# Holding back units of keys, queries and values into the first pairs of the last element, and signalling the scaling per half

### Which function is being tuned?

```python
kv = context @ w_kv                      # 256 rows of context per element, 16 heads of 64
k, v = jnp.split(kv, 2, axis=-1)
q = _split_heads(x @ w_q)
dots = jnp.einsum('bhid,bhjd->bhij', q, k) * scale
attn = jax.nn.softmax(dots, axis=-1)
out = jnp.einsum('bhij,bhjd->bhid', attn, v)
out = jax.nn.relu(out @ w_out1) @ w_out2 # then a layer norm, residual, layer norm
...
gates, expert_idx = jax.lax.top_k(probs, K)   # routing of each row to two experts
```

### What does the change do?

In the last element (n = 3), k3 and q3 are no longer made at the end of element 2, nor v1 and v3 before pair 0. They are made one each after the scores in pairs 0 to 3: k3, q3, v1, v3. The maximum of pair 1 moves behind the other end units on VectorE. GpSimd's scaling of a pair goes half of the rows by half, in all elements, and each half is signalled by itself. The loads of the experts' first weights wait for v3 as before, and now stand ahead of the store of element 2 and the load of the residual of element 3; the second weights come after those.

```diff
@@ -908,21 +908,31 @@
 
     AHEAD_AT = {PAIRS - 4: "c", PAIRS - 3: "k0", PAIRS - 2: "k1", PAIRS - 1: "k2"}
 
+    HELD_AT = {0: "k3", 1: "q3", 2: "v1", 3: "v3"}
+
     def ahead(n, p):
         return AHEAD_AT.get(p) if n < B - 1 else None
 
+    def held(n, p):
+        return HELD_AT.get(p) if n == B - 1 else None
+
+    def first_values(n):
+        return [0, 2] if n == B - 1 else [0, 1, 2, 3]
+
     def routed(n, p):
         return ROUTED_AT.get(p) if n > 0 else None
 
     def start_units(n):
-        units = [f"v{u}" for u in range(4)] + ["t0,0", "t0,1"]
+        units = [f"v{u}" for u in first_values(n)] + ["t0,0", "t0,1", held(n, 0)]
         for p in range(1, PAIRS):
-            units += [f"t{p},0", f"t{p},1", ahead(n, p), f"o{p - 1}" if p < PAIRS - 1 else None, routed(n, p)]
+            units += [f"t{p},0", f"t{p},1", ahead(n, p) or held(n, p), f"o{p - 1}" if p < PAIRS - 1 else None, routed(n, p)]
         return [u for u in units if u]
 
     def end_units(n):
         heads = [f"o{PAIRS - 2}", f"o{PAIRS - 1}"]
-        return heads + (["k3", "x", "h", "q0", "z", "q1", "q2", "q3"] if n < B - 1 else ["h", "z"])
+        if n == B - 1:
+            return heads + ["h", "z"]
+        return heads + [u for u in ["k3", "x", "h", "q0", "z", "q1", "q2", "q3"] if n < B - 2 or u not in HELD_AT.values()]
 
     ORDER = [(None, u) for u in INPUTS]
     for n in range(B):
@@ -1052,12 +1062,12 @@
                 inputs(i + 2, i)
                 store(i)
                 residual(i + 1)
+            sp.wait_ge(unit_ready, number(B - 1, "v3") + 1)
+            sp.wait_ge(router.bias_stored, 16 * 2 * router.PARTS)
+            experts.load(sp, 0, 1)
             store(B - 2)
             residual(B - 1)
-
-            sp.wait_ge(unit_ready, number(B - 1, "v3") + 1)
-            sp.wait_ge(router.bias_stored, 16 * 2 * router.PARTS)
-            experts.load(sp)
+            experts.load(sp, 1, 2)
             sp.wait_ge(*heads_done)
             experts.load_biases(sp)
             store(B - 1)
@@ -1091,14 +1101,14 @@
             for i in range(B):
 
                 for p in range(PAIRS):
-                    for j in range(2):
-                        for tt in range(TT):
+                    for tt in range(TT):
+                        for j in range(2):
                             if j == 0 and tt == 0:
                                 pool.wait_ge(recip_made, i * PAIRS + p + 2)
                                 pool.sem_inc(pool_gate, 1)
                             e = E[:, p % 4, j, tt, :]
                             ins = nc.gpsimd.tensor_scalar(e, e, recip[:, p % 4, j, tt:tt + 1], 1.0, ALU.mult, ALU.mult)
-                    ins.then_inc(normal, 1)
+                        ins.then_inc(normal, 1)
                 if i > 0:
                     copy_rows(i - 1)
                     dispatch(i - 1)
@@ -1189,12 +1199,13 @@
                 score_pair(e, 0)
                 keys_or_queries(n, "q2")
                 score_pair(e, 1)
-                keys_or_queries(n, "q3")
+                if e < B - 1:
+                    keys_or_queries(n, "q3")
 
             def probabilities_transposed(n, p):
 
-                pe.wait_ge(normal, n * PAIRS + p + 2)
                 for tt in range(TT):
+                    pe.wait_ge(normal, (n * PAIRS + p) * TT + tt + 2)
                     to = bank(n, f"t{p},{tt}")
                     for j in range(2):
                         for st in range(TT):
@@ -1282,19 +1293,27 @@
 
             def step(n):
                 last = n == B - 1
-                for u in range(4):
+                for u in first_values(n):
                     values(n, u)
-                    if u == 1:
+                    if u == first_values(n)[len(first_values(n)) // 2 - 1]:
                         score_pair(n, 2)
                 for p in range(PAIRS):
                     probabilities_transposed(n, p)
                     if p + 3 < PAIRS:
+                        if last and p == 3:
+                            drained(n, "q3")
                         score_pair(n, p + 3)
+                    if held(n, p) in ("v1", "v3"):
+                        values(n, int(held(n, p)[1]))
+                    elif held(n, p):
+                        keys_or_queries(n, held(n, p))
                     if ahead(n, p) == "c":
                         transposed(n, "c", c_in, c_loaded)
                     elif ahead(n, p):
                         drained(n, "c")
                         keys_or_queries(n, ahead(n, p))
+                    if last and p == 5:
+                        drained(n, "v3")
                     if p >= 1:
                         weigh_values(n, p - 1)
                     if routed(n, p):
@@ -1304,7 +1323,8 @@
                     project_heads(n)
                     project_out(n)
                     return
-                keys_or_queries(n, "k3")
+                if n < B - 2:
+                    keys_or_queries(n, "k3")
                 transposed(n, "x", x_in, x_loaded)
                 project_heads(n)
                 drained(n, "x")
@@ -1379,17 +1399,19 @@
                 last = n == B - 1
                 exponentials(n, 0)
                 copy_unit(n, "v0")
-                copy_unit(n, "v1")
+                if not last:
+                    copy_unit(n, "v1")
                 exponentials(n, 1)
                 copy_unit(n, "v2")
-                copy_unit(n, "v3")
+                if not last:
+                    copy_unit(n, "v3")
                 for p in range(PAIRS):
                     copy_unit(n, f"t{p},0")
                     copy_unit(n, f"t{p},1")
                     if p + 2 < PAIRS:
                         exponentials(n, p + 2)
-                    if ahead(n, p):
-                        copy_unit(n, ahead(n, p))
+                    if ahead(n, p) or held(n, p):
+                        copy_unit(n, ahead(n, p) or held(n, p))
                     if 1 <= p < PAIRS - 1:
                         copy_unit(n, f"o{p - 1}")
                         if routed(n, p):
@@ -1694,6 +1718,8 @@
                         route_weights(n - 1)
                     if unit in ("q2", "q3"):
                         maxima(n + 1, int(unit[1]) - 2)
+                if n == B - 2:
+                    maxima(n + 1, 1)
                 if not last:
                     normalise(n)
 
@@ -1890,8 +1916,9 @@
                                           bounds_check=self.shared.blocks * P - 1,
                                           oob_is_err=False).then_inc(self.xb_loaded[position % self.XB], 16)
 
-    def load(self, sp):
-        for n, (src, to) in enumerate(self.pieces):
+    def load(self, sp, first, last):
+        for n in range(first * self.NE, last * self.NE):
+            src, to = self.pieces[n]
             sp.dma_start(to, src).then_inc(self.loaded[n // self.together], 16)
 
     def round_piece(self, act, e):
```

### Where does the old version spend its time?

How to read it: one execution, slowest core, us unless ns; L and a number is a source line. 1 busy time by engine, 2 the same in 40 slices (tenths; PEclk the granted TensorE clock), 3 DMA queues, 4 the chain that set the end, 5 groups by cost and what they waited for, 6 DMA issues and landing times.

```text
span 493.9 us, 8174 instructions; the slowest of 8 cores (488.1 to 493.9 us)
## 1 busy us (share of the span) xinstructions
PE 414.3 (84%) x2678; PEld 329.0 (67%) x2678; DVE 326.1 (66%) x840; ACT 205.3 (42%) x545; POOL 164.3 (33%) x276
## 2 busy tenths in 40 slices
PE   4398989887699999999999899985678799999800
PEld 3266667655677788767987688753566688788700
DVE  0959897976577647787488928787848255433344
ACT  4323334424268823873178524776112122222003
POOL 5300202010305501545034521545814555454302
PEclk9789998999799999999999999987959999999955
DMA  6862272524210001101010010797101213321052
GB/s 181 220 149 76 76 171 70 133 74 129 58 44 2 1 4 43 44 24 45 22 44 2 3 43 2 220 320 229 55 26 44 78 59 109 97 64 52 2 170 85
DMA packets 36484, 40.35 MB, mean 82 GB/s; under 512 B 4979, under 2 KB 31862, under 8 KB 36441
## 3 DMA queue, kind: packets, MB, share of 16 engines
q1 hardware_dynamic: 33468, 32.46, 23.4%
q0 software_dynamic: 2976, 7.38, 4.7%
HBM read 25.60 MB, written 11.47 MB: 75 GB/s over the span
## 4 chain that ended last, share of the span: by engine, by line
PE 50%; DVE 15%; DMA 4%; ACT 4%; POOL 3%; issue 3%; another core or an unknown queue 1%; SPq 0%; POOLq 0%; ACTq 0%; DVEq 0%
PE c_ring L61 6%; PE e_yps L68 6%; PE c_ring L63 5%; PE c_ring L62 5%; PE c_score L1179 4%; PE c_ring L1214 3%; PE c_ring L1202 3%; DVE c_top L1438 2%; PE e_hps L61 2%; PE e_hps L62 2%; PE e_hps L63 2%; PE e_tps L2074 2%; ACT c_E L1365 2%; POOL e_xb L1888 1%
## 5 line engine op out<-in xcount | busy, mean ns | idle before, releaser
L1100 POOL TENSOR_SCALAR c_E<-c_E,c_recip 128x256 f32<-128x256 f32 x128 | 59.0, 479 | 76.6 <-DVE c_recip L1444 76.6
L1365 ACT ACTIVATE c_E<-c_score,c_bias 128x256 f32<-128x256 f32 x128 | 58.9, 482 | 0.0
L68 PE MATMUL e_yps<-e_w,e_hT 128*128 x184 | 43.5, 379 | 0.0
L1202 PE MATMUL c_ring<-s_ident,c_E 128*128 128x128 f32 x256 | 36.7, 284 | 6.3 <-POOL c_E L1100 4.8
L1438 DVE TENSOR_REDUCE c_top<-c_score 128x4 f32<-128x1024 f32 x32 | 39.0, 1220 | 3.4 <-PE c_score L1179 3.1
L1202 PEld LDWEIGHTS c_ring<-s_ident,c_E 128*128 128x128 f32 x256 | 28.6, 144 | 15.9 <-POOL c_E L1100 10.8
L1214 PE MATMUL c_ring<-c_PT,c_V 128*64 128x256 f32 x256 | 35.7, 405 | 3.9 <-issue 3.5
L2002 POOL DMA_INDIRECT expert_shares<-e_y_sb,e_xb x23 | 24.5, 1067 | 39.9 <-DVE e_y_sb L2191 36.3
L68 PEld LDWEIGHTS e_yps<-e_w,e_hT 128*128 128x128 f32 x184 | 33.2, 190 | 3.9
L462 PE MATMUL g_grp<-g_level_x,g_level_k 128*128 128x256 f32 x128 | 29.8, 381 | 2.0 <-issue 1.1
L2184 DVE COPY e_hT<-e_tps 128x512 f32<-128x512 f32 x23 | 15.9, 689 | 22.2 <-PE e_tps L2074 19.3
(11 more groups left out here) (265 smaller groups left out, 1164.6 us busy)
## 6 DMA issues: line engine op xcount, KB each, us to landing
e_w_raw<-in_L_ffn_w_dram SPq DMA_DIRECT2D x8, 512.0 KB, 10.2
e_w<-in_L_ffn_w_dram SPq DMA_DIRECT2D x8, 512.0 KB, 13.6
dispatched_rows<-s_unfilled SPq DMA_DIRECT2D x1, 3036.0 KB, 15.4
c_wkv_raw<-in_L_xattn_w_kv_dram SPq DMA_DIRECT2D x4, 512.0 KB, 6.5
e_share<-expert_shares SPq DMA_DIRECT2D x8, 256.0 KB, 5.9
g_level_x<-g_level_q SPq DMA_DIRECT2D x16, 96.0 KB, 2.3
g_x_in<-in_x_dram SPq DMA_DIRECT2D x4, 256.0 KB, 8.5
g_base_x<-g_base_f SPq DMA_DIRECT2D x16, 64.0 KB, 2.0
```

The source lines that it names most:

```text
L68: return nc.tensor.matmul(out, w, m, start=first, stop=last, skip_group_check=True)
L1100: ins = nc.gpsimd.tensor_scalar(e, e, recip[:, p % 4, j, tt:tt + 1], 1.0, ALU.mult, ALU.mult)
L1202: mm = nc.tensor.transpose(to[:, m * P:m * P + P], E[:, p % 4, j, tt, st * P:st * P + P], ident[:])
L1365: ins = nc.scalar.activation(E[:, p % 4, j, tt, :], score[:, 2 * (p % 2) + j, tt, :], ACT.Exp, bias=bias[:, p % 4, j, tt:tt + 1], scale=SCALE,
```

### How long did it take before?

| what | value |
|---|---|
| time, median of 3 runs | 496.79 us (496.65 to 496.82) |
| the profiled execution's own time | 495.65 us |
| its span on the slowest core | 493.9 us |
| TensorE busy | 414.3 us (84%) |
| VectorE busy | 326.1 us (66%) |
| ScalarE busy | 205.3 us (42%) |
| GpSimd busy | 164.3 us (33%) |
| chain that ended last, shares | TensorE 50%, VectorE 15%, DMA 4%, ScalarE 4%, GpSimd 3% |

### What happened to the run time?

Slower: a run takes 1.3% more time than it did.

The changed kernel takes 503.19 us (median of 6 runs), the kernel before 496.81 us in the same comparison: slower, ratio 1.0128, 95% interval 1.0113 to 1.0143, so 5.6 to 7.1 us.

The account below looks back on a forecast made before the run. TensorE was taken to bind first where the change acts, then VectorE. Terms 2.6 + 1.2 - 0.5 - 1.0 + 1.4 = +3.7 us gave 500.5 us, range 497.3 to 504.0, slower 0.81.

Parts of the forecast that it names:

- TensorE would idle about 2.9 us ahead of the scores of pair 2: Last element: with only v0 left before score 2, TensorE idles about 2.9 us; score 2 starts only 0.3 us earlier.
- The scores of pair 6 would end 2.6 us later: Last element, behind score 2: v3 leaves (-1.46 us), k3, q3 and v1 come in (+4.38), so score 6 ends 2.6 us later.
- v3 ahead of the weighing of pair 2: Last element: v3 stands ahead of weighing pair 2, whose copy VectorE takes before the routing; another 1.2 us.
- k3's leaving: End of element 2: part of k3's time is given back there, 0.5 us.
- the scaling signalled per half: Element 0: signalling the scaling per half gives back about 0.5 us at each of two places, 1.0 us.
- Late loads of the experts' weights and a loss of clock: Expert weights start some 15 us later, meeting dispatch and gathers, and TensorE's idling may cost clock: together 1.4 us, an estimate.
- The rival that the later start of the experts' loads is the main cause: Experts' weights load about 17 us later and collide with the dispatch; loads alone would give 502 us or more; no chance given.

### Why the direction was right and the size too small

The change made the kernel 6.4 us slower (503.19 against 496.81 us). The main cause: q3 and v1, beside v0, were what TensorE did in the last element while it waited for the exponentials of pair 0, ahead of the scores of pair 2. With them held, it stands idle for 2.45 us, then runs at a lower clock for a while (0.66 of full on average up to the scores of pair 3), and makes the held units later, in a stretch where it has no free time. From the scores of pair 2 to the end of those of pair 6 it takes 19.76 us instead of 15.21. v3, which stood behind the scores of pair 2, now stands right ahead of the weighing of pair 2 and delays the routing by another 1.6 us. With q3, v1 and v3 put back and k3 alone held, the stretch took 16.35 us, the delay of the routing was gone, and the whole path from the first scores of element 0 to the fifth gather of rows for the experts came within 1.0 us of the kernel before; in the changed kernel it is 6.3 us longer.

The steps of the prediction, one by one:

- TensorE would idle about 2.9 us ahead of the scores of pair 2, and these would come only 0.3 us earlier. Measured: 2.45 us idle, 0.27 us earlier. Right: the maximum of pair 0 on VectorE, which follows the residual, came no earlier.
- The scores of pair 6 would end 2.6 us later, as three units go in and one goes out. Measured from the first scores of the element: 27.31 against 23.03 us, 4.3 us later. With k3 alone held it was 24.17 us, so q3, v1, v3 and the clock make 3.1 us of this. The units were counted rightly; 1.6 us of the 1.7 us in excess is TensorE's clock, which the prediction held in a later term.
- v3 ahead of the weighing of pair 2 would hold up the routing by 1.2 us. Measured: 1.60 us, the whole time that v3 stands in the chain of waits. With v3 made behind the weighing and copied behind the routing's choice, the choice came as soon as before, and the routing's last instruction 1.0 us sooner than in the changed kernel. Right, a little small.
- k3's leaving would give back 0.5 us and the scaling signalled per half 1.0 us. Measured: 0.95 us for the scaling, alone in the kernel before; 0.75 us is left for k3 of the 1.59 us by which the path from element 0 to the last element became shorter. With k3 alone held that path was as short as in the changed kernel (158.84 us). Right, k3 a little small.
- Late loads of the experts' weights and a loss of clock would cost 1.4 us together, an estimate that no row stood behind. This is the term that was mis-sized. The clock cost 1.6 us: in a run of the changed kernel with v3 moved behind the weighing, two cores with the same wait took 19.78 us with the clock lowered and 18.18 us without. The loads cost 2.05 us from the routing's last instruction to the fifth gather (17.46 us before, 19.51 after), and with the loads alone moved in the kernel before it was 19.57 us. Together 3.65 us instead of 1.4.

The sum, 4.28 + 1.60 - 1.59 + 2.05 = 6.34 us, is the measured 6.4 us; 2.25 us of the 2.7 us that the prediction fell short is the last term, and 0.4 us is v3. The rival that the later start of the experts' loads is the main cause falls: alone they cost 2 to 2.5 us, and all that lies ahead of the routing's last instruction stayed where it was.

On the slowest core of the changed kernel, products of 512 columns began every 0.23 us before the idle time and every 0.43 us behind it; the mean granted clock from the scores of pair 2 to those of pair 3 was 0.66 instead of 1.00. The Trainium skill ("TensorE: Matmul & The Clock Gate", What's actually happening) says that the array runs at 1.2 GHz by default and that activity releases it to 2.4 GHz. The trace agrees: the clock fell behind idle time, and to about half the rate.

### What carries over to other kernels?

Before work is moved out of a stretch in order to start the next one sooner, look at what the next one waits for: if its release comes from another engine's chain, the work was free where it stood. Here q3 and v1 were made in a wait that lasts anyway: score 2 came only 0.27 us earlier without them. A full engine has no room for such work later, and here the idle time of 2.45 us cost 1.6 us of clock on top. A move on one engine also moves the transfers that its buffers release: look at which small transfers the bulk load will then run beside (here the dispatch and the first gathers, 2.05 us).

### What did the runs show of the hardware?

After the same 2.45 us of idle time TensorE's clock fell on all 8 cores of the changed kernel (mean granted clock 0.65 to 0.67 up to the scores of pair 3) and on three of the four cores read of a variant with v3 behind the weighing of pair 2 (19.74 to 19.78 us from the scores of pair 2 to the end of those of pair 6), but not on the fourth (18.18 us). With v2 made in the wait, 1.08 to 1.10 us of idle time were left, and the clock stayed at 1.00 on all 8 cores. The Trainium skill ("TensorE: Matmul & The Clock Gate", What's actually happening) also says that how many products run slow varies from run to run of one kernel; here it varied between the cores of one run.

GpSimd's four scatters of one element land 4.69 us behind the last issue in the kernel before, where the experts' load is ending (DMA busy at a share of 0.72 from the routing's last instruction to the first gather, and of 0.13 from 344 to 347 us), and 7.24 us with the loads alone moved later, where the load is in full flow (share 1.01, same core). The Trainium skill ("DMA: Bandwidth & Descriptors", Queues, rings and completion order) says that each DMA engine takes turns between the queues that have work for it; a slower landing beside a load that keeps DMA busy agrees, though no run here shows the turns themselves.
